# Output projection in the first two banks, first attention values ahead of x2's turn, x2's hidden products split around the low-rank ones, x1 ahead of the moments

**Trace summary.** How to read it: one execution, slowest core, us unless ns; L and a number is a source line. 1 busy time by engine, 2 the same in 40 slices (tenths; PEclk the granted TensorE clock), 3 DMA queues, 4 the chain that set the end, 5 groups by cost and what they waited for, 6 DMA issues and landing times.

```text
span 462.5 us, 10671 instructions
## 1 busy us (share of the span) xinstructions
PE 393.4 (85%) x4444; PEld 235.3 (51%) x4444; DVE 339.4 (73%) x634; ACT 232.1 (50%) x340; POOL 178.3 (39%) x143
## 2 busy tenths in 40 slices
PE   5999787778789879987998799879887888899984
PEld 4698456445445545454545454545454445634532
DVE  1447759877996689778977887588748768986774
ACT  1011145883864668456854586467647657503010
POOL 3002999663134134413441334133513452344231
PEclk9999975869999999999999999999999999989996
DMA  6738999987668185827773656252536041423011
GB/s 226 300 106 212 260 261 304 255 229 239 134 184 240 68 221 149 233 88 192 179 211 109 175 151 174 102 137 96 145 130 161 28 136 47 120 69 91 1 46 45
DMA packets 93127, 72.34 MB, mean 156 GB/s; under 512 B 71443, under 2 KB 78679, under 8 KB 92695
## 3 DMA queue, kind: packets, MB, share of 16 engines
q1 hardware_dynamic: 88503, 54.07, 42.6%
q0 software_dynamic: 3424, 11.54, 7.6%
q10 hardware_dynamic: 1152, 6.05, 4.0%
HBM read 50.37 MB, written 21.27 MB: 155 GB/s over the span
## 4 chain that ended last, share of the span: by engine, by line
PE 54%; DVE 26%; issue 9%; ACT 6%; POOL 3%; DMA 1%; SPq 0%; DVEq 0%; POOLq 0%; ACTq 0%
PE ph L837 16%; PE pp L794 5%; PE ph L846 5%; PE ph L794 4%; PE pp L855 3%; PE pk L732 2%; DVE h L1751 2%; PE pk L837 1%; PE pp L865 1%; DVE xn L1855 1%; DVE hid L1785 1%; DVE stats L1801 1%; PE pp L1063 1%; DVE stats L1759 1%; PE pp L846 1%
## 5 line engine op out<-in xcount | busy, mean ns | idle before, releaser
L523 POOL TENSOR_TENSOR demod<-demod,neghalf 128x32 f32<-128x32 f32 x8 | 44.9, 5670 | 39.0 <-DVE demod L1584 39.0
L1271 ACT ACTIVATE bd<-kc,own 128x512 f32<-128x512 f32 x62 | 40.3, 717 | 0.0
L1260 ACT ACTIVATE bd<-kc,own 128x512 f32<-128x512 f32 x50 | 32.0, 720 | 0.0
L802 PE MATMUL pk<-ident,osb 128*128 128x128 f32 x128 | 21.2, 290 | 8.7 <-DVE osb L1663 4.9
L837 PE MATMUL ph<-tT,w 128*128 128x512 f32 x56 | 27.5, 636 | 1.0 <-DVE tT L1756 0.7
L846 PE MATMUL ph<-w,hid 128*128 128x256 f32 x112 | 27.9, 392 | 0.0
L837 PE MATMUL ph<-x2T,w 128*128 128x512 f32 x56 | 25.8, 604 | 0.0
L837 PE MATMUL ph<-hnT,w 128*128 128x512 f32 x56 | 25.7, 601 | 0.0
L560 POOL TENSOR_TENSOR attnT<-attnT,style 128x1024 f32<-128x1024 f32 x6 | 11.6, 1938 | 36.3 <-DMA attnT<-av_dram 36.3
L837 PE MATMUL ph<-xnT,w 128*128 128x512 f32 x56 | 25.2, 592 | 0.0
L794 PE MATMUL pp<-xT,kwT 128*128 128x512 f32 x48 | 22.2, 605 | 2.8 <-DVE xT L1702 2.8
(11 more groups left out here) (342 smaller groups left out, 946.9 us busy)
## 6 DMA issues: line engine op xcount, KB each, us to landing
up_gb<-up_dram SPq DMA_DIRECT2D x10, 512.0 KB, 8.6
xin<-in_x SPq DMA_DIRECT2D x8, 512.0 KB, 5.2
kt<-k_dram SPq DMA_DIRECT2D x8, 512.0 KB, 5.0
vt<-v_dram SPq DMA_DIRECT2D x16, 256.0 KB, 4.5
x1r<-x_dram SPq DMA_DIRECT2D x8, 512.0 KB, 7.5
av_dram<-av SPq DMA_DIRECT2D x8, 512.0 KB, 4.1
attnT<-av_dram SPq DMA_DIRECT2D x8, 512.0 KB, 4.0
down_gb<-down_dram SPq DMA_DIRECT2D x7, 512.0 KB, 6.0
```

The costliest lines, as they stand in the source:

```text
L523: gp.tensor_tensor(q, q, neghalf[:, 0:4 * CB].rearrange("p (l a b) -> p l a b", l=2, a=2), ALU.pow).then_inc(gs_dem, 1)
L802: ins = tr(pk[:, o:o + 128], osb[:, h, 128 * i:128 * i + 128], ident[:, :])
L1260: fn(kb[:, h, :, 16 * b:16 * b + 16], kc[:, h, :, :], ACT.Copy, scale=own4[:, 0, b:b + 1]).then_inc(s, 1)
L1271: fn(vb[:, h, :, 16 * b:16 * b + 16], vc[:, h, :, :], ACT.Copy, scale=own4[:, 1, b:b + 1]).then_inc(s, 1)
```

**Old kernel.**

- time, median of 3 (lowest to highest): 464.28 us (463.31 to 465.48)
- profiled execution, its own time: 464.3 us
- span of the profiled execution: 462.5 us
- mean granted TensorE clock: 0.959
- TensorE matmul busy: 393.4 us (85%)
- VectorE busy: 339.4 us (73%)
- ScalarE busy: 232.1 us (50%)
- GpSimd busy: 178.3 us (39%)
- chain that ended last: TensorE 54%, VectorE 26%, issue 9%, ScalarE 6%, GpSimd 3%

**Task.**

```python
x = x + (up(relu(down(x))) + x)            # x0: down/up matrices per batch, 64 wide inside
x = x + x @ (U_b V) + bias_b               # x1: U_b = cond @ W_dec + b_dec, rank 30
kx = modulated_linear(x, cond, k_w)        # 16 heads of 16, q = k = v = kx
A  = softmax(kx_head @ kx_head^T / 4)      # over the 16 heads of one position
x = x + modulated_linear(A @ kx, cond, o_w)   # x2: the output projection
h, t, s = normalised x with table gains; m, n, r = x + small networks(cond)
x = x + layernorm(silu(cat(w*h, w*t, w*m, w*n, w*r, w*s) @ int_W1 + int_b1) @ int_W2 + int_b2)
```

**Modification.** In the loop's step, four things move. The output projection of every chunk after the first goes into P01 (before: into ph while a chunk a exists), so it no longer waits for v_yn, and u_sums, which uses P01's first bank, now waits for v_o. The first values come ahead of x2's turns. x2's hidden products are cut into two halves by output bank, with v_sums between them. On VectorE, u1 comes ahead of the second score shift, and x1 and ys ahead of the moments of x2.

```diff
+            def hidden_half(o, x):
+                for k in range(2):
+                    mm(ph[:, 512 * o:512 * o + 512], w1[:, 4 + k, 128 * o:128 * o + 128], x[:, k, :], start=(k == 0),
+                       stop=False, skip_group_check=True)
...
                 if d is not None and not first(d):
                     after(pe, g_ao, d)
-                    if a is None:
-                        proj(P01, owT, attnT, p_o)
-                    else:
-                        after(pe, v_yn, d - 1, 4)
-                        proj(ph, owT, attnT, p_o)
+                    proj(P01, owT, attnT, p_o)
                 if v is not None and not first(v):
                     after(pe, a_bk1, v, 6)
                     scores(1, p_s1)
                 if a is not None and a > 2:
+                    after(pe, v_o, d)
                     u_sums(a, x0)
+                if v is not None:
+                    after(pe, a_et0, v, 2)
+                    after(pe, a_bv0, v, 4)
+                    values(0, p_av0)
                 if d is not None:
...
                     ins.then_inc(p_x2k, 1)
-                if v is not None:
-                    after(pe, a_et0, v, 2)
-                    after(pe, a_bv0, v, 4)
-                    values(0, p_av0)
-                if a is not None and a > 2:
-                    after(pe, a_x2k, a - 3)
-                    v_sums(a)
                 if d is not None:
                     if first(d):
                         pe.wait_ge(vs_last, 1)
                     after(pe, v_o, d)
                     after(pe, v_yn, d - 1, 4)
-                    hidden(4, x2T, p_hx, start=True)
+                    hidden_half(0, x2T)
+                if a is not None and a > 2:
+                    after(pe, a_x2k, a - 3)
+                    v_sums(a)
+                if d is not None:
+                    hidden_half(1, x2T)
...
-                    tt(by_batch2(tmp_o[:, :, :]), by_batch2(halves(P01 if a is None else ph[:, :])),
+                    tt(by_batch2(tmp_o[:, :, :]), by_batch2(halves(ph[:, :] if first(d) else P01)),
                        per_batch2(demod[:, 1, :, :], d), ALU.mult).then_inc(v_o, 1)
...
+                if a is not None and a > 2:
+                    u1_sums(a)
                 if v is not None:
                     after(ve_, p_s1, v)
                     shift(1, v, v_max1, v_sub1)
                 if d is not None and first(d):
                     weight_sums()
-                if a is not None and a > 2:
-                    u1_sums(a)
                 if a == 3:
                     sample_down(4)
+                if a is not None:
+                    x1_sums(a, x0, ys)
                 if d is not None:
                     after(ve_, a_x2k, d)
...
-                if a is not None:
-                    x1_sums(a, x0, ys)
```

**Effect.** Slower: a run takes 0.75% more time than it did.

| | before | after |
|---|---|---|
| time, median of 20 runs each | 464.36 us | 467.64 us |
| ratio of after to before, 95% interval | | 1.0075 [1.0047, 1.0102] |
| profiled execution, its own time | 464.3 us | 470.83 us |
| span of the profiled execution | 462.5 us | 469.0 us |
| mean granted TensorE clock | 0.959 | 0.955 |

The change makes the kernel 0.75% slower, 3.3 us. The work is the same, as the busy times show; what is new is waiting. Ratios and their intervals compare fast runs alone; runs over 1.5% above the fastest of their kernel count as slow and stand in the medians only. Steps are counted from 0, as in the loop. By that count the rows of before stand at the end of step 4, not 3.

The account below looks back on a forecast made before the run. Neither TensorE nor VectorE alone was taken as the limit: they hand work to each other, VectorE closing the loop. About 0.05 to 0.2 us gained a step, under 1 us in all, gave 463.6 us, range 460.8 to 466.2.

Parts of the forecast that it names:

- its wait of 1.46 us: Output projection waiting for VectorE to finish with bank pair ph; in the other pair it starts about 256.6 instead of 258.10.
- VectorE's 1.08 us of idle ahead of tmp_o: VectorE's idle before tmp_o, said to vanish, moving tmp_o from 261.81 to 260.73 us.
- v_sums would end late: Low-rank products, placed behind half of x2's hidden products, were put to end at 267.2 us; VectorE's x1 must wait.
- 2.4 us of idle: Idle removed in a steady step, said to come back as one wait, with the moments that could fill it placed behind.
- 7.60 us of work: VectorE's work from resuming to the end of xn: 266.74 to 274.34 before, put at 267.25 to 274.85 after.
- what closes the loop: End of a step: VectorE closes the loop, as the key product opening the next step follows xn in its order.
- a small gain per step: Key product starting at 274.85 against 274.89 us, taken as a gain of about 0.05 to 0.2 us a step.
- xn's delay of 0.5 us: End of xn in a steady step, put at 274.85 us against 274.34 before.
- 0.55 us of idle: VectorE's idle between xn and the key product, said to be no longer needed because the key product's matmuls end earlier.
- under 1 us of gain: Total over four full steps and one in part, at about 0.05 to 0.2 us a step.
- four full steps and one in part: The steps over which the gain of about 0.05 to 0.2 us each was summed, under 1 us in all.
- The way to slower that was named: Turn of xn 0.5 us later, carried on by TensorE; five steps at 0.6 us make 467.3; slower by over 0.5%: 0.14.

**Why the prediction was wrong.**

The prediction was 463.6 us with 460.8 to 466.2 as its range; 467.64 us was measured, 0.75% over before.

**Main cause.** VectorE's x1 and ys were put ahead of the moments of x2. x1 needs the second low-rank products, v_sums, which the same change sets behind half of x2's hidden products; the moments, whose input is ready by then, stand behind x1. So VectorE waits 2.09 us in a full step, and xn, which opens the next step, ends late. With the moments put back ahead of x1, and all else as changed, the kernel took 460.41 us against 463.42 before (0.9943 [0.9910, 0.9977]); with x1 ahead as the only change it took 466.06 us (1.0062 [1.0037, 1.0087]). The rest of the change is thus worth about 0.6% of gain, and this piece turns it into a loss.

**What the prediction had right.** The projection would start without its wait of 1.46 us, VectorE's 1.08 us of idle ahead of tmp_o would go, v_sums would end late and 2.4 us of idle would come back as one wait ahead of x1. All of it is in the trace: no wait in front of tmp_o, 2.09 us in front of x1. From the end of that wait to the end of xn it put 7.60 us of work, and 7.60 us were measured.

**The step that failed: what closes the loop.** The prediction took VectorE's key product kx, which follows xn, for what opens the next step. It compared the starts of that product (274.85 against 274.89 us) and concluded a small gain per step, since xn's delay of 0.5 us would be paid by the 0.55 us of idle in front of the key product. That idle was worth nothing: the next step goes by the end of xn. From the end of xn in step 3 (steps counted from 0) to the start of tmp_o in step 4 it took 34.78 us before, with the key product starting 0.54 us behind xn, and 34.78 us with x1 moved alone, where it started as xn ended. After the change it took 33.62 us, with the key product starting as xn ended, and 33.60 us with the moments put back, where it started 0.54 us behind.

Behind the key product stands h, VectorE's first product of xn with the gains, and beside it runs GpSimd's x2k, which starts as xn ends. In steps 1 to 5 of every trace h ended 1.07 to 1.10 us after x2k. From the end of xn to the end of h it took 3.53 us before (274.34 to 277.87) and 3.54 us after (278.80 to 282.34); the earlier start only made h longer, 2.49 us instead of 1.84. From the start of tmp_o to the end of xn VectorE needs 1.35 us more than before (13.88 against 12.53): 2.09 us of wait in place of 0.74. From the end of xn to the next tmp_o the change saves 1.16 us. That leaves a loss of 0.19 us, as step 4 shows (47.51 against 47.32 us from one turn of xn to the next). Step 2 gained 0.21 us, and steps 3 to 6 lost 0.20, 0.19, 0.42 and 0.24: over them the trace shows 0.84 us lost, where under 1 us of gain was forecast.

The Trainium skill, page "SBUF — State Buffer", section "SBUF: two separate sides", states that VectorE and GpSimd share one pair of ports as an exclusive lock, which a VectorE instruction with two inputs in SBUF needs against a GpSimd instruction that reads SBUF, and that the lock is held for a whole instruction while the other blocks. The trace agrees: h, whose inputs both lie in SBUF, ends 1.09 us behind GpSimd's end wherever it starts, and its neighbour without x2k beside it takes 1.22 us. The key product, which reads one input from PSUM, took its 1.22 us beside x2k.

**The second miss: step 1 had no price of its own.** The prediction summed four full steps and one in part by the rows of a full step. In step 1 ScalarE's value blocks are late; the first values, now ahead of x2's turns, wait 2.35 us, and turns, v_sums and x1 wait with them. From the start of tmp_o to the turn of xn step 1 takes 18.16 us instead of 15.69, 2.47 us, most of the loss in the trace. The change in step 1 alone cost 0.38% [0.02, 0.74]. A part of it is the clock: behind that idle the granted clock fell to 0.60, and from the start of the values to that of v_sums it took 5.44 us, against 3.78 us with the moments put back, where the clock stayed at 1.00. By these two an estimated 1.7 of the 2.47 us go with the lower clock. With the values behind the turns again the stretch is 15.93 us; with the moments ahead of x1 it is 15.87 us although the values still wait 2.41 us; the clock fell in neither. Moving the values alone, in the kernel before, makes it 16.98 us, with the clock at 0.57. How much the order alone costs in step 1 stays open.

**The way to slower that was named** put down 467.3 us, and 467.64 us came. That is luck: the turn of xn did come late, but the five steps lost 0.84 us together and not 0.6 us each, and in the trace step 1 held the rest.

**What stays open.** The part of a trace from tmp_o in step 1 to the turn of xn in step 6 does not hold all that was measured. With only the values of step 1 put back, the kernel took 467.40 us, 0.9% over before, where that part is 1.1 us longer; and the change in steps 2 to 6 alone lost 2.6 us [1.3, 3.9] where it is 1.0 us longer. Each trace is of one execution. One candidate was seen and not tested: in step 6 the values, moved ahead, leave TensorE 2.91 us of idle in one piece before the turn of xn, where before there were 1.78 and 1.68 us. Step 7, from turn to turn of xn, took 43.60, 42.36, 41.52 and 40.65 us in the four kernels with that order (the whole change, the moments put back, the values of step 1 put back, steps 2 to 6 alone), against 40.42 to 40.67 us in the four without. In the same order those four measured 0.2, 1.6, 3.1 and 1.6 us more than that part of their traces gives, while the change in step 1 alone and x1 ahead alone, which lack that order, measured 0.7 and 0.2 us less. That fits the candidate and does not show it.

**What to carry to other kernels.**

When two engines hand work to each other, follow a change to the operation that really starts the next round, here the end of xn, and check what the third engine does behind it: an idle gap that closes in front of an operation that then meets a busy port is no gain. In an engine's fixed order, put what is ready ahead of what still waits on a product that the change itself moved back. Cost the first, partly filled round by its own rows; a producer that is early in a full round can be late there.

**What the runs showed of the hardware.**

The granted clock fell behind single idle stretches of TensorE, and not always. In step 1 an idle of 2.35 to 2.41 us in front of the first values was followed by clocks of 0.57 to 0.60, as means of the 4 us around the values and turns, in three traces (the turns of x2 took 1.87 to 1.97 us instead of 1.06), and by no fall in the fourth, where the moments were put back. In the changed kernel the clock of single microseconds there was 0.50 (from 123 to 126 us). In step 6 the values, moved ahead of the turns, join two idle stretches of before into one of 2.91 us. TensorE before, then the turn of xn after the change, then with the change in steps 2 to 6 alone:

```profile
355.99 1.06 PE L1063 MATMUL pp<-ident,x2T 128*128 128x128 f32 x8 [1.78 <-issue]
...
363.40 1.09 PE L855 MATMUL pp<-ident,xn 128*128 128x128 f32 x8 [1.68 <-DVE xn L1855]
```

```profile
368.29 1.74 PE L861 MATMUL pp<-ident,xn 128*128 128x128 f32 x8 [2.91 <-DVE xn L1860]
```

```profile
364.51 1.09 PE L869 MATMUL pp<-ident,xn 128*128 128x128 f32 x8 [2.91 <-DVE xn L1884]
```

The same idle, and 1.74 us against 1.09: the clock fell behind it in two of the four kernels with that order. The Trainium skill, page "TensorE: Matmul & The Clock Gate", section "Part 1: The HAM clock gate (the "warmup" mystery)", says that the lower clock is the default state and that activity lifts it to the higher one. The two levels seen here, 0.50 and 1.00 of full speed, fit; that the lower one is the default no run here shows.
